# Step 0 of a gated graph network: the first two sums by column halves, with state turns and products of ones ahead of them

### Which function is being tuned?

```python
h = relu(layernorm(x))                     # x: 2048 x 256
state = h
for _ in range(5):                         # adj: 2048 x 2048, of 0 and 1
    s_in, s_out = state @ in_W.T + in_b, state @ out_W.T + out_b
    a_in, a_out = adj @ s_in, adj.T @ s_out
    a = concat([a_in, a_out, state])       # 2048 x 768
    r, z = sigmoid(a @ r_W.T + r_b), sigmoid(a @ z_W.T + z_b)
    h_hat = tanh(concat([a_in, a_out, r * state]) @ h_W.T + h_b)
    state = (1 - z) * state + z * h_hat
x = x + tanh(state @ o1_W.T + o1_b) @ o2_W.T + o2_b
h = relu(layernorm(x))
s = where(sum(adj, 1) > 0, adj @ h[:, 0], 0)
out = x + relu(h @ w_self.T + s[:, None] * sum(w_neigh, 1))
```

### Which lines change?

The first two sums are done in two halves of 256 columns: left halves of both, then the three turns of the gates' own weights, then right halves of both. The left halves need adjacency tiles 0 and 1 alone, the right halves tiles 2 and 3. The first two turns of the state move ahead of the sums, into banks of their own, and 48 products of ones follow them. All other turns, the spreading of the degrees and part of VectorE's building of pieces move to other places. ScalarE's order of casts changes with it. At the end of the kernel, the last quarter of the second normalisation goes to VectorE, the head's scale is put into the normalisation, and the rectifier comes behind the turn.

```diff
-TURN_ADJ_AT = {(0, 8): 4, (0, 22): 5, (1, 2): 6, (1, 12): 7, (1, 24): 8, (2, 2): 9, (2, 14): 10, (2, 26): 11,
-               (3, 6): 12, (3, 18): 13, (3, 28): 14, (4, 0): 15}
-TURN_X_AT = {(1, 18): 0, (1, 30): 1, (2, 8): 2, (2, 20): 3, (3, 0): 4, (3, 12): 5, (3, 24): 6, (4, 6): 7}
-SPREAD_AT = {(8, 16): (0, 1), (9, 0): (2, 3), (9, 16): (4, 5), (10, 0): (6, 7)}
-DEG_TOP_AT = (7, 20)
+TURN_ADJ_AT = {(0, 16): 2, (1, 20): 3, (0, 40): 4, (0, 56): 5, (1, 42): 6, (1, 56): 7, (2, 8): 8, (2, 18): 9,
+               (2, 30): 10, (3, 10): 11, (3, 24): 12, (4, 4): 13, (4, 14): 14, (4, 24): 15}
+TURN_X_AT = {(2, 12): 2, (2, 24): 3, (3, 2): 4, (3, 14): 5, (3, 28): 6, (4, 8): 7}
+SPREAD_AT = {(8, 24): (0, 1), (9, 8): (2, 3), (9, 24): (4, 5), (10, 8): (6, 7)}
+DEG_TOP_AT = (8, 8)
...
-X_BANKS = [2, 3]
+X_BANKS = [4, 5, 2, 3, 2, 3, 2, 3]
+
+WARM_ON = 48
...
             first_left(0)
             first_left(2)
             cast(2)
+            first_left(1)
+            first_left(3)
             cast(3)
             park_combined(2)
-            first_left(1)
-            first_left(3)
             cast(4)
+            cast(5)
+            cast(6)
+            cast(7)
             own_weights(0)
-            cast(5)
             own_weights(1)
-            cast(6)
             own_weights(2)
-            cast(7)
...
             take_adj(0)
+            take_adj(1)
             first_low(0)
-            take_adj(1)
             first_low(2)
+            first_state(0)
+            first_state(1)
             take_adj(2)
-            take_adj(3)
             first_low(1)
             first_low(3)
+            take_adj(3)
...
             bias_term(0)
             take_adj(4)
+            take_adj(5)
+            take_adj(6)
+            take_adj(7)
             low_own(0)
...
-            build(5)
+            build(4)
             split_uv0(6)
-            build(5)
+            build(2)
             split_uv0(7)
...
             for i in range(12, 16):
-                build(3)
+                build(4)
                 split_uv0(i)
...
+            def normalise_last():
+
+                for j in range(TILES - 4, TILES):
+                    ins = nc.vector.tensor_scalar(h2[:, j, :], x1[:, j, :], mv[:, j, 0:1], rstd[:, j:j + 1],
+                                                  ALU.subtract, ALU.mult)
+                ins.then_inc(h2_dve, 1)
...
+                elif i == 2:
+
+                    pe.wait_ge(state_first, 2)
                 for k in range(8):
                     last = nc.tensor.transpose(bank[RING[i % 3]].bitcast(F16)[:, k * P:(k + 1) * P],
...
+            def first_groups():
+
+                for half in range(2):
+                    for g in range(2):
+
+                        pe.wait_ge(adj_t_ready, 2 if half == 0 else 4)
+                        pe.wait_ge(sigma_ready if g == 0 else biases_ready, 1)
+                        for i in range(32):
+                            if (g, 32 * half + i) in TURN_ADJ_AT:
+                                turn_adj(TURN_ADJ_AT[g, 32 * half + i])
+                            if i % 16 == 0:
+                                pe.wait_ge(first_split, ((1, 2), (3, 4))[g][i // 16])
+                            group0(g, i, half)
+                    if half == 0:
+                        for q in range(3):
+                            turn_own_w(q)
...
             turn_adj(0)
             turn_adj(1)
-            turn_own_w(0)
-            turn_adj(2)
-            turn_adj(3)
-            turn_own_w(1)
-            turn_own_w(2)
-
-
-            for g in range(12):
+            turn_x(0)
+            turn_x(1)
+            pe.wait_ge(biases_ready, 1)
+            for _ in range(WARM_ON):
+                mm(bank[1][:, 0:P], ones16[:, :], ones16[:, :], start=True, stop=True)
+
+
+            first_groups()
+            for g in range(2, 12):
                 whole_group0(g)
```

More of the change, by code:

```diff
@@ L143, in gnn_kernel @@
         h2col = sb("h2col", [P, 2, 4, PER_CHUNK, 2], F16)
+        h2pos = sb("h2pos", [P, PER_CHUNK], F32)
         h2sum = sb("h2sum", [P, PER_CHUNK], F32)
@@ L312, in gnn_kernel @@
         h2_ready = sem("h2_ready")
+        h2_dve = sem("h2_dve")
         h2_turned = sem("h2_turned")
@@ L885, in turned_h2 @@
                     act.wait_ge(h2_turned, FT * c + f + 1)
-                    nc.scalar.activation(h2t[:, HI, f, chunk_of(c)], bank[b], ACT.Copy,
-                                         scale=HEAD_SCALE).then_inc(h2t_hi, 1)
+                    nc.scalar.activation(h2t[:, HI, f, chunk_of(c)], bank[b], ACT.Relu).then_inc(h2t_hi, 1)
             def park(c):
@@ L903, in _ @@
             normalise(2)
-            normalise(3)
             park(0)
@@ L992, in first_state @@
                 nc.vector.tensor_scalar(state_t[:, f, chunk_of(c)].rearrange("p (b n e) -> p b e n", b=2, e=2),
-                                        bank[X_BANKS[i % 2]].rearrange("p (b e n) -> p b e n", b=2, e=2),
+                                        bank[X_BANKS[i]].rearrange("p (b e n) -> p b e n", b=2, e=2),
                                         0.0, 1.0 / STATE_SCALE, ALU.max, ALU.mult).then_inc(state_first, 1)
@@ L1059, in _ @@
             take_adj(4)
+            take_adj(5)
+            take_adj(6)
+            take_adj(7)
             low_own(0)
-            take_adj(5)
             low_own(1)
-            take_adj(6)
             low_own(2)
-            take_adj(7)
             bias_term(1)
-            first_state(0)
             take_adj(8)
+            first_state(2)
             bias_term(2)
-            first_state(1)
             take_adj(9)
-            first_state(2)
+            first_state(3)
             take_adj(10)
             low_combined(0)
-            first_state(3)
+            first_state(4)
             take_adj(11)
-            first_state(4)
+            first_state(5)
             take_adj(12)
             low_combined(1)
-            first_state(5)
+            first_state(6)
             take_adj(13)
-            first_state(6)
+            first_state(7)
             take_adj(14)
@@ L1085, in _ @@
             take_adj(15)
-            first_state(7)
             dve.wait_ge(adj_cast, TILES)
@@ L1464, in norms @@
                 inverse_root(sl)
+                link(nc.vector.tensor_scalar(rstd[:, sl], rstd[:, sl], HEAD_SCALE, None, ALU.mult))
                 nc.vector.scalar_tensor_tensor(shift[:, sl], mv[:, sl, 0], -1.0, rstd[:, sl],
                                                ALU.mult, ALU.mult).then_inc(norm_ready, 1)
+            def normalise_last():
[3 more added lines that the diff above has]
+                ins.then_inc(h2_dve, 1)
@@ L1468, in split_column @@
             def split_column(i):
-                dve.wait_ge(h2_ready, 2 * i + 2)
+                dve.wait_ge(h2_ready, i + 2)
+                if i == 1:
+                    dve.wait_ge(h2_dve, 1)
                 cols = h2[:, 8 * i:8 * i + 8, 0].rearrange("p (k j) -> p k j", k=2)
-                link(nc.vector.tensor_scalar(h2col[:, i, 0:2, :, 0], cols, HEAD_SCALE, None, ALU.mult))
-                link(nc.vector.scalar_tensor_tensor(h2col[:, i, 0:2, :, 1], cols, HEAD_SCALE, h2col[:, i, 0:2, :, 0],
-                                                    ALU.mult, ALU.subtract))
@@ L1475, in split_column @@
-                link(nc.vector.tensor_tensor(h2sum[:, :], cols[:, 0, :], cols[:, 1, :], ALU.add))
-                link(nc.vector.tensor_scalar(h2col[:, i, 2, :, 0], h2sum[:, :], HEAD_SCALE, None, ALU.mult))
+                link(nc.vector.tensor_scalar(h2col[:, i, 0:2, :, 0], cols, 0.0, None, ALU.max))
+                link(nc.vector.scalar_tensor_tensor(h2col[:, i, 0:2, :, 1], cols, 0.0, h2col[:, i, 0:2, :, 0],
+                                                    ALU.max, ALU.subtract))
+                link(nc.vector.tensor_scalar(h2pos[:, :], cols[:, 0, :], 0.0, None, ALU.max))
@@ L1477, in split_column @@
+                link(nc.vector.scalar_tensor_tensor(h2sum[:, :], cols[:, 1, :], 0.0, h2pos[:, :], ALU.max, ALU.add))
+                link(nc.vector.tensor_copy(h2col[:, i, 2, :, 0], h2sum[:, :]))
                 nc.vector.tensor_scalar(h2col[:, i, 3, :, :], h2col[:, i, 1, :, :], -1.0, None, ALU.mult)
-                nc.vector.scalar_tensor_tensor(h2col[:, i, 2, :, 1], h2sum[:, :], HEAD_SCALE, h2col[:, i, 2, :, 0],
-                                               ALU.mult, ALU.subtract).then_inc(h2col_ready, 1)
+                nc.vector.tensor_tensor(h2col[:, i, 2, :, 1], h2sum[:, :], h2col[:, i, 2, :, 0],
+                                        ALU.subtract).then_inc(h2col_ready, 1)
@@ L1483, in split_h2 @@
                     dve.wait_ge(h2t_hi, FT * c + f + 1)
-                    nc.vector.scalar_tensor_tensor(h2t[:, LO, f, chunk_of(c)], bank[b], HEAD_SCALE,
+                    nc.vector.scalar_tensor_tensor(h2t[:, LO, f, chunk_of(c)], bank[b], 0.0,
                                                    h2t[:, HI, f, chunk_of(c)],
```

(41 more changed lines are left out.)

### Where does the old version spend its time?

The page is one execution under the profiler, slowest core; times in us unless marked ns, Lnnn a source line. Parts: engine busy times, 40 slices in busy tenths (PEclk is TensorE's granted clock), DMA queues, the critical chain, the costliest instruction groups (busy, mean ns, idle before and its releaser), DMA issues.

```text
span 1086.8 us, 13207 instructions
## 1 busy us (share of the span) xinstructions
PE 1066.9 (98%) x5431; PEld 526.1 (48%) x5431; DVE 660.8 (61%) x997; ACT 381.3 (35%) x576; POOL 115.1 (11%) x107
## 2 busy tenths in 40 slices
PE   7799999999999999999999999999999999999997
PEld 6454444444444444444444454444444444444475
DVE  6998978687577238715722862473287337426777
ACT  4966323243223223323322332232243323223344
POOL 1329090000030000000000000000000000400000
PEclk9899999999999999999999999999999999999998
DMA  9930000000000000000000000000000030000002
GB/s 348 355 112 1 1 1 1 1 1 1 1 1 1 1 1 1 1 1 1 1 1 1 1 1 1 1 1 1 1 1 1 1 116 6 1 1 1 1 2 78
DMA packets 9675, 28.24 MB, mean 26 GB/s; under 512 B 776, under 2 KB 4752, under 8 KB 7568
## 3 DMA queue, kind: packets, MB, share of 16 engines
q1 hardware_dynamic: 9616, 27.40, 6.9%
HBM read 25.30 MB, written 2.10 MB: 25 GB/s over the span
## 4 chain that ended last, share of the span: by engine, by line
PE 93%; DVE 2%; ACT 2%; SPq 1%; DMA 1%; issue 1%; DVEq 0%; ACTq 0%
PE psum L1711 43%; PE psum L1693 36%; PE psum L1604 10%; PE psum L1796 1%; DMA work<-adj_dram 1%; PE psum L1835 1%; ACT Xv L879 1%; PE psum L1954 1%; SPq L378 1%; PE psum L1590 1%; ACT Xv L498 0%; DVE Xv L1514 0%; DVE Xv L1524 0%; PE psum L1579 0%; PE psum L1979 0%
## 5 line engine op out<-in xcount | busy, mean ns | idle before, releaser
L1711 PE MATMUL psum<-work,W 128*128 128x512 f16 x2160 | 469.1, 379 | 0.0
L1711 PEld LDWEIGHTS psum<-work,W 128*128 128x128 f16 x2160 | 211.3, 98 | 253.4
L1693 PE MATMUL psum<-Xv,Lp 128*128 128x512 fp8e4 x896 | 197.0, 379 | 0.0
L1693 PE MATMUL psum<-Xu,Lp 128*128 128x512 fp8e4 x896 | 196.7, 379 | 0.0
L1693 PEld LDWEIGHTS psum<-Xu,Lp 128*128 128x128 f16 x896 | 87.8, 98 | 104.7
L1693 PEld LDWEIGHTS psum<-Xv,Lp 128*128 128x128 f16 x896 | 87.8, 98 | 103.5
L639 ACT ACTIVATE psum<-psum,biases,inv 128x512 f32<-128x512 f32 x80 | 60.1, 751 | 208.2 <-DVE psum L1192 208.2
L1175 DVE SCALAR_TENSOR_TENSOR work<-work,u_scale 128x512 f16<-128x512 f32 x48 | 36.4, 759 | 130.5 <-ACT work L616 130.5
L1191 DVE SCALAR_TENSOR_TENSOR psum<-work,c_gate,psum 128x512 f32<-128x512 f16 x120 | 89.9, 749 | 20.7 <-PE psum L1711 19.7
L463 POOL TENSOR_TENSOR work<-work 128x512 f32<-128x512 f32 x16 | 20.8, 1302 | 703.7 <-ACT work L585 703.7
L1192 DVE SCALAR_TENSOR_TENSOR psum<-work,c_gate,psum 128x512 f32<-128x512 f16 x120 | 90.7, 756 | 4.2
(11 more groups left out here) (177 smaller groups left out, 901.2 us busy)
## 6 DMA issues: line engine op xcount, KB each, us to landing
work<-adj_dram SPq DMA_DIRECT2D x16, 1024.0 KB, 8.1
Xv<-x_dram SPq DMA_DIRECT2D x8, 256.0 KB, 7.3
Xv<-x_dram SPq DMA_DIRECT2D x4, 512.0 KB, 7.8
out_dram<-Xv SPq DMA_DIRECT2D x8, 256.0 KB, 2.0
Xu<-L_gnn_r_W_dram SPq DMA_DIRECT2D x1, 768.0 KB, 6.7
Xu<-L_gnn_z_W_dram SPq DMA_DIRECT2D x1, 768.0 KB, 8.3
Xu<-L_gnn_h_W_dram SPq DMA_DIRECT2D x1, 768.0 KB, 9.8
Xu<-L_gnn_o_W_dram SPq DMA_DIRECT2D x2, 256.0 KB, 3.2
```

The lines of the kernel that those rows point to most:

```text
L1693: last = mm(bank[SET_BANKS[d][b]], Lp[:, part, piece, i, :], moving(d, p, right, i), start=(fresh and i == 0 and part == HI), stop=(i == H ...
L1711: last = mm(b, W16[:, wp, q, k, m * P:(m + 1) * P], src, start=(first and i == 0 and j == 0), stop=(final and i == len(kts) - 1 and j == 2))
```

### How fast was the old version?

| | |
|---|---|
| median time | 1089.97 us (1089.58 to 1091.11) |
| profiled execution | 1088.56 us, span 1086.8 us |
| TensorE busy | 1066.9 us (98%) |
| VectorE busy | 660.8 us (61%) |
| ScalarE busy | 381.3 us (35%) |
| granted TensorE clock, 30 to 40 us | 0.66 |
| granted TensorE clock, 40 to 1060 us, in each stretch read | 1.00 |
| TensorE's share of the chain that ended last | 93% |

### What was expected?

TensorE was taken to bound the kernel from the first sum at 36.77 us until the heads. From 1089.97 us, 1.2 us for the front and 0.3 us for the end were subtracted, giving 1088.5 us, range 1086.0 to 1090.8.

### What happened to the run time?

The kernel needs nearly the same time, 0.15% less.

The changed kernel took 1088.43 us (median), the kernel before 1089.78 us on the same chips: a ratio of 0.9985, with a 95% interval of 0.9978 to 0.9992. That is 1.35 us by the medians, and small: both kernels scatter by over 1 us from one execution to the next. Two of the changed kernel's 16 executions, of 1609 and 2918 us, are left out of the ratio as slow, and no trace here shows their cause. The two profiled executions differ by less, 1086.6 us against 1086.8 us of span, so one pair of traces can't carry the explanation alone.

The account below looks back on a forecast made before the run.

Parts of the forecast that it names:

- the front: Work up to the gates of step 0: first half sum 4.2 us sooner, less added turns and new waits, about 1.2 us gained.
- the end: Second normalisation: four on ScalarE beside four on VectorE instead of eight on ScalarE, less VectorE's added operations, about 0.3 us gained.
- The start of the first sum: First half sum on TensorE: after two adjacency evictions and one low half on VectorE, near 32.6 us, 4.2 us sooner.
- a net three turns: TensorE behind the new start: two adjacency and three own-weight turns come, two state turns leave, costing 1.3 us.
- halving the sums: First two sums on TensorE: products of halved columns should cost the same in total.
- The new waits of TensorE: Waits on VectorE behind the new start: three, of 0.5, 0.7 and 0.5 us.
- the state's evictions: Turn of adjacency tile 2 on TensorE: waits for both state evictions on VectorE, estimated at 0.6 us each, costing 0.5 us.
- the left operand of the second sum: Second sum on TensorE: its operand comes after VectorE's eviction of adjacency tile 2, a wait of 0.7 us.
- the eviction of adjacency tile 7: Third sum on TensorE: waits for this work on VectorE, 0.5 us.
- moved late enough not to stall: Degrees and VectorE's builds of pieces: placed late enough to cause no stall; no separate size given.
- the way to slower: Gap behind the 48 products of ones: clock drops, 64 half products cost about 6.9 us more, near 1093 us; slower 0.12.

### Why was the prediction right in its sum, and wrong in two terms?

The prediction said 1088.5 us, made of 1.2 us from the front and 0.3 us from the end; the time was 1088.43 us. That the sum came out is luck: in the traces the end gave twice its share, and the front's 1.2 us do not show.

**Main cause of the measured outcome.** The part that the traces show lies at the end of the kernel: the last quarter of the second normalisation moved from ScalarE to VectorE. In four profiles with the new end the column sum starts 31.59 to 31.61 us behind the head's first output products, in four with the old end 32.22 to 32.26 us. That is 0.65 us of the 1.35 us, without exception. Put alone into the kernel before, the new end gave a ratio of 0.9989 (0.9981 to 0.9998), about 1.2 us. The front alone, with the old end put back, gave 0.9996 (0.9987 to 1.0005), about 0.4 us and not clear of zero. These two intervals overlap, so the times do not show which part gives more, and the other 0.7 us are argued below, not shown.

**The end, predicted 0.3 us.** The mechanism was right and the size too small. The prediction priced VectorE's share at half of 3.13 us and charged four small operations; the four normalisations took 1.38 us, ScalarE's four 2.08 us where its eight had taken 4.04 us, and the turn of the last quarter no longer waited for ScalarE: both turns ran through in 1.96 us. Whether the end gives more than the 0.65 us that the traces show stays open; the interval holds both.

**The start of the first sum, predicted 4.2 us sooner.** Right: 32.79 us was measured for an estimate of 32.6, against 36.77 before. The turns that now stand behind this start cost the 1.3 us predicted (a net three turns at 0.45 us). A product of half the columns steps by 0.108 us and one of all columns by 0.216 us, so halving the sums cost no time.

**The new waits of TensorE.** The prediction had three: 0.5 us for the state's evictions, 0.7 us for the left operand of the second sum, 0.5 us for the eviction of adjacency tile 7 ahead of the third sum. This term was mis-sized: they took 0.60, 1.04 and 0.80 us. And one step failed outright, that column sums of the adjacency (its degrees) and VectorE's building of pieces were moved late enough not to stall. The seventh sum waited 0.56 us and the eighth 0.2 us for ScalarE to copy earlier sums out of PSUM (to park them), since in ScalarE's queue these copies stood behind column sums. With 3.2 us of waits, where the old order had 0.3 us, and 1.3 us of added work, a start 3.98 us sooner is used up; in the pair of traces the gates of step 0 even start 0.31 us later. An experiment shows it: with VectorE's order changed by one instruction and the parking two columns sooner, the gates start 1.74 us sooner against the first normalisation and the kernel takes 1086.43 us, a ratio to the kernel before of 0.9972 (0.9963 to 0.9981).

**The clock.** The prediction took the full clock for the likelier case, and named its loss as the way to slower, near 1093 us. The granted clock was 1.00 from 30 to 40 us, against 0.66 before. Without the 48 products of ones it was 0.50 from 32 to 36 us, 16 half products took 3.57 us and not 1.91, and the time was 1089.40 us. So the ones hold the clock up, but their loss costs about 1.0 us by the medians and not 4.5: the prediction had all 64 half products slow, while the third block, 20 of them, already took the 2.34 us of the full clock, and the slow ones fill waits that were there anyway. The Trainium skill gives two levels of this clock, 1.2 and 2.4 GHz (TensorE: Matmul & The Clock Gate, What's actually happening). The runs agree: the first 16 half products step by 0.21 us without the ones and by 0.108 us with them.

**Ones in the old front.** With 88 products of ones put into the kernel before, and nothing else changed, its first sum started 0.65 us sooner than in the profile of the kernel before but its gates only 0.07 us, since TensorE then waited 0.72 us for ScalarE's cast of adjacency tile 4. The time was 1089.17 us against 1089.92 us, a ratio of 0.9995 (0.9986 to 1.0004), about as much as the whole new front gives. So it is not shown that the column halves give anything beyond what the ones give.

**What the prediction did not see.** The profile of the kernel before shows a higher granted clock than most of its executions had. Of 33 executions of the kernel before, 29 had 0.990 or 0.991 and four had 0.993, as its profile has; the 23 at 0.990 took 1090.22 us on average, the four at 0.993 1088.74 us. The 14 executions of the changed kernel that count had 0.994 to 0.996. A profile at 0.991 with the old front, that of the new end alone, shows what lies behind it: a granted clock of 0.50 from 34 to 38 us, 2.81 us for the first eight products and not 1.98, and gates 106.29 us behind the first normalisation, against 105.66 us in the profile of the kernel before and 105.79 us in that of the changed kernel. So in most executions the front may well gain the 0.5 us between 106.29 and 105.79, which with the 0.65 us of the end is most of the 1.35. This rests on one profile, and the mean clock does not tell a slow front from a slow end: it is argued, not shown.

The old front also follows the adjacency's arrival: with two loads put ahead of it, the cast of adjacency tile 1 came 1.84 us later, the first sum 1.83 us later, and the kernel took 1091.14 us. The new front's chain of waits goes through the load of x (to 18.2 us) and then VectorE; its gates came 105.79 and 105.77 us behind the first normalisation with that cast 1.1 us apart. A late adjacency may thus add to the front's gain; how often it comes late was not counted, and the changed kernel was not run with it late.

### What carries over to other kernels?

- A start brought forward is worth only what the next waits leave: list, for each engine's queue, what comes right behind the moved work and in which order it is consumed. The Trainium skill advises to find the gaps of the engine that is to be improved, see what releases each, and make that start sooner (Perfetto Trace Analysis, Optimization Strategy). The traces agree: done here through the order of a few instructions, it brought the gates of step 0 1.74 us forward.
- When a diff has a second part that its name leaves out, time each part alone: here that part, the end, is the one whose gain every trace shows.
- For differences of a few tenths of a microsecond, compare the distance between two milestones inside each trace, over several profiles, and not the spans of two. Look first whether the profile has the mean granted clock of most timed executions: here the one of the kernel before had not.

### What did the runs show of the hardware?

With the same code, the last 72 products took 8.02 us in two profiles and 9.45 to 9.69 us in six. The stretches show why; the first fence is the kernel before with the new end alone, the second the changed kernel:

```profile
1071.00:1080.00 9.00, 8.86 (x111) 7.77 (x108) 7.92 (x19) 3.54 (x6) 0.00 (x0) 1.00 0.26 99
```

```profile
1071.00:1080.00 9.00, 9.00 (x81) 7.50 (x79) 7.76 (x19) 3.12 (x5) 0.00 (x0) 0.81 0.24 89
```

The granted clock in that stretch is 1.00 in the two profiles, and 0.81 to 0.90 in the six. The 0.81 is a mean: in the changed kernel the clock is 0.57 from 1071 to 1075 us and 1.00 from 1075 to 1080 us. In the old front the first eight products likewise took 1.98 us in one profile and 2.81 us in another with the same code ahead of them. At the end this moves the time by about 1.0 us: from the start of the 72 products to the end of the span it is 14.4 us in the two profiles and 15.2 to 15.5 us in the six. The whole gain of the change is 1.35 us. The Trainium skill says that the number of products that run at the lower clock when a kernel starts varies from run to run (TensorE: Matmul & The Clock Gate, What's actually happening). The traces here show the like at about 37 us and at the end of the kernel.
